# Norm steps, preparation steps and first maxima placed elsewhere in a four-layer cross-attention and expert kernel

## The edit

1. The 24 preparation steps for layer 2 are put at units 0, 1, 3, 5, 6, 8, ... 38 of layer 1's expert stage, where they stood at every second unit, 0 to 46.
2. In that stage's last six units TensorE also makes the first six maxima products of layer 2's attention, in PSUM bank 4; VectorE reads each one unit later, and the sixth at the head of the attention.
3. In layer 2's attention the norm steps of a slot come one or two segments later (`LAG`).
4. The last double norm of layer 2's expert stage loses its second scaling, its transpose, its copies and its low half there; they come after the first `shift` and the first scores of layer 3's attention. Each of the twelve maxima products there, and the first shift, get filler products behind or beside them.
5. In layer 3's attention the norm steps lie at other heads, statistics apart from the residual, and each scaling is cut into two halves at neighbouring heads.

```diff
-        def dve_scale(dve, m, second=False):
+        def dve_scale(dve, m, second=False, parts=range(QT)):
...
-            for j in range(QT):
+            for j in parts:
                 last = nc.vector.tensor_scalar(xn[:, j, :], src[:, j, :], mv[:, j, 0:1], rstd[:, j:j + 1],
                                                ALU.subtract, ALU.mult)
-            last.then_inc(out_, 1)
+            if j == QT - 1:
+                last.then_inc(out_, 1)
...
-        STEPS2 = {2 * k: k for k in range(24)}
+        STEPS2 = {5 * k // 3: k for k in range(24)}
...
+        LAG = {1: (2, 3, 5, 6), 2: (3, 4, 7, 7)}
...
+        EARLY2 = 6
+
+        def max_bank(l, b, j):
+
+            return 4 if l == 2 and b == 0 and j < EARLY2 else j % max_banks(l, b)
...
(pe_attn3)
+            pe_keep_clock(pe, 4, spare=3)
             pe_shift(pe, s, 0)
+            pe_keep_clock(pe, 2, spare=3)
             for u in range(3):
                 scores(u)
+            pe_norm(pe, norm_behind(B - 1))
...
-                if h == 6:
+                if h == 9:
                     if b == B - 1:
                         pe.wait_ge(F[3]["c"], 1)
                     pe_norm(pe, norm3(b))
...
(pe_dense; act_dense, dve_dense and pool_dense likewise with LAG[l][2], [0], [3])
-            for j in range(12):
+            for j in range(0 if l == 1 else EARLY2, 12):
                 pe_max(pe, l, 0, j)
...
-                if t - 3 in m:
+                if t - LAG[l][1] in m:
                     if b:
                         pe.wait_ge(done, B * 2 * l + b)
-                    pe_norm(pe, m[t - 3])
+                    pe_norm(pe, m[t - LAG[l][1]])
...
(dve_dense)
-            for j in range(12):
+            for j in range(0 if l == 1 else EARLY2 - 1, 12):
...
(pool_attn3)
-                if h == (0 if b == 0 else 4):
+                if u == 2:
+                    pool_low(pool, norm_behind(B - 1))
+                if h == (5 if b else 2):
                     pool_rstd(pool, nx)
-                if h == 2 and nx["double"]:
+                if h == 7 and nx["double"]:
                     pool_rstd(pool, nx, True)
-                if h == 10:
+                if h == 12:
                     pool_low(pool, nx)
...
(act_attn3: act_norm(norm_behind(B - 1)) at u == 2, act_norm(norm3(b)) at h == 11 instead of 8)
...
(dve_attn3)
-                if h == 0 and b == 0:
-                    dve_stats(dve, nx)
...
                     dve_res(dve, 3, s, b - 1)
+                if h == (3 if b else 0):
                     dve_stats(dve, nx)
-                if h == 1 and b == 0:
-                    dve_scale(dve, nx)
+                first = 6 if b else 3
+                if h in (first, first + 1):
+                    dve_scale(dve, nx, parts=(0, 1) if h == first else (2, 3))
+                if h == 5 and nx["double"]:
                     dve_stats(dve, nx, True)
-                if h == 3 and b == 0:
-                    dve_scale(dve, nx, True)
-                if h == 4 and b:
-                    dve_scale(dve, nx)
+                if h in (7, 8) and nx["double"]:
+                    dve_scale(dve, nx, True, (0, 1) if h == 7 else (2, 3))
...
(pe_f1, in the loop over g)
+                if g >= G1 - EARLY2:
+                    if g == G1 - EARLY2:
+                        step_taken(pe, 2, 23)
+                        pe.wait_ge(R["ml"], HB[2] + NH[2])
+                    pe_max(pe, 2, 0, g - G1 + EARLY2)
...
(dve_f1, after add(g - 3))
+                if g > G1 - EARLY2:
+                    dve_max(dve, 2, 0, g - 1 - G1 + EARLY2)
...
(pe_f2, before the last two pe_down2)
-            pe_norm(pe, norm_behind(B - 1))
(act_f2, end)
-            act_norm(act, norm_behind(B - 1))
(dve_f2)
-                if u == 8 and nx["double"]:
+                if u == 8 and nx["double"] and b < B - 1:
                     dve_scale(dve, nx, True)
(pool_f2, end)
-            pool_low(pool, norm_behind(B - 1))
...
(the order of stages, i == 3)
                         dve_shift(dve, L[i], 0, NH[i], 12)
+                        dve_scale(dve, norm_behind(B - 1), True)
...
                             pe_max(pe, i, 0, j)
+                            pe_keep_clock(pe, 1, spare=3)
```

More of the change, by code:

```diff
@@ L732, in pe_max @@
                 pe.wait_ge(N["xh"], turn_of(2 * l, b) + 1)
-            nb = max_banks(l, b)
+            nb = 1 if max_bank(l, b, j) == 4 else max_banks(l, b)
             if j >= nb:
@@ L736, in pe_max @@
             xq = xh[:, b, 128 * q:128 * q + 128]
-            o = bank(j % nb, n * KC)
+            o = bank(max_bank(l, b, j), n * KC)
             last = nc.tensor.matmul(o, xq, Mh[:, b, h0:h0 + n, :].rearrange("p h k -> p (h k)"), start=True, stop=l != 1)
@@ L751, in dve_max @@
             dve.wait_ge(s["mxp"], b * 12 + j + 1)
-            nc.vector.tensor_reduce(mx[:, q, h0:h0 + n], bank(j % max_banks(l, b), n * KC).rearrange("p (h k) -> p h k", h=n),
+            nc.vector.tensor_reduce(mx[:, q, h0:h0 + n], bank(max_bank(l, b, j), n * KC).rearrange("p (h k) -> p h k", h=n),
                                     AX, ALU.max).then_inc(s["mx"], 1)
@@ L967, in act_dense @@
                         copy_out(b - 1)
-                    if t - 5 in m:
-                        act_norm(act, m[t - 5])
+                    if t - LAG[l][2] in m:
+                        act_norm(act, m[t - LAG[l][2]])
                     if t == 8 and b < B - 1:
@@ L999, in dve_dense @@
                         dve_max(dve, l, b + 1, j)
-                    if t - 2 in m:
-                        dve_scale(dve, m[t - 2])
+                    if t - LAG[l][0] in m:
+                        dve_scale(dve, m[t - LAG[l][0]])
                     if t == 1 and b:
@@ L1030, in pool_dense @@
                         pool_low(pool, norm_ahead(l))
[L1031 to L1034, removed]
+                    if t - LAG[l][0] in m:
+                        pool_rstd(pool, m[t - LAG[l][0]])
+                    if t - LAG[l][3] in m:
+                        pool_low(pool, m[t - LAG[l][3]])
         def pe_shift(pe, s, b):
@@ L1113, in act_attn3 @@
                 act_exp(act, s, 0, u, KC, src=bank(2 + u % 3, S, KC))
+                if u == 2:
+                    act_norm(act, norm_behind(B - 1))
+                if h == 11:
+                    act_norm(act, norm3(b))
                 if h >= 11:
@@ L1117, in act_attn3 @@
                     copy_out(b * 8 + h - 3)
-                if h == 8:
-                    act_norm(act, norm3(b))
                 if h == 7 and b == B - 1:
```

## The program it belongs to

```python
x = x + _L0_xattn_ref(ctx_1024, _layernorm(x), mask, ...)
x = x + _L0_ffn_ref(_layernorm(x), ...)
x = x + _L1_xattn_ref(_layernorm(x), ctx_1024, ctx_1024, mask, ...)   # 16 heads of 8
x = x + _L1_ffn_ref(_layernorm(x), ...)     # shared 512 hidden, 8 experts of 128, top 2
x = x + _L2_xattn_ref(_layernorm(x), ctx_1024, ...)                   # 16 heads of 8
x = x + _L2_ffn_ref(_layernorm(x), ...)     # 8 experts and a shared one
x = x + _L3_xattn_ref(_layernorm(x), ctx_1024, ...)                   # own layernorm inside, 16 heads of 64
x = x + _L3_ffn_ref(_layernorm(x), ...)     # 16 experts, top 6
...
def _L3_xattn_ref(x, context, ln_gamma, ln_beta, w_q, w_kv, w_out, b_out, gate):
    xn = _layernorm(x, ln_gamma, ln_beta)
    q = (xn @ w_q).reshape(B, SQ, NUM_HEADS, DIM_HEAD)
    kv = context @ w_kv
    ...
    scores = jnp.einsum('bqhd,bkhd->bhqk', q * SCALE, k)
    attn = jax.nn.softmax(scores, axis=-1)
    out = jnp.einsum('bhqk,bkhd->bqhd', attn, v).reshape(B, SQ, INNER)
    out = out @ w_out + b_out
    return out * jnp.tanh(gate[0])
```

## Where the time went without the edit

| | before |
|---|---|
| time, median of 3 | 1309.27 us |
| the profiled execution | 1307.21 us, its span 1305.4 us |
| TensorE busy | 1087.1 us (83%) |
| VectorE busy | 855.9 us (66%) |
| ScalarE busy | 739.7 us (57%) |
| GpSimd busy | 689.0 us (53%) |
| the chain that ended last | PE 57%, DVE 22%, POOL 8%, issue 7%, ACT 5% |

### One profiled run, no edit

One profiled execution on the slowest core, in us unless ns is written; L12 is line 12 of the kernel. 1 busy time (PEld: TensorE's weight loads), 2 busy tenths in 40 slices (PEclk: granted clock), 3 DMA queues, 4 the chain that ended last, 5 costly groups with the idle time before them and its releaser, 6 DMA issues.

```text
span 1305.4 us, 26314 instructions
## 1 busy us (share of the span) xinstructions
PE 1087.1 (83%) x10021; PEld 691.4 (53%) x10150; DVE 855.9 (66%) x2193; ACT 739.7 (57%) x1501; POOL 689.0 (53%) x688
## 2 busy tenths in 40 slices
PE   4478988989996899999798987779888969888876
PEld 2235555555654454555465644445555537666765
DVE  3666766767634896445378865558878764664697
ACT  3246665756674642444576646656776746555455
POOL 2246555655685531545376766624454545554366
PEclk9789998999997899999799999988998979989988
DMA  4000100000002100000000000010000000000000
GB/s 164 0 2 18 33 12 23 18 17 18 24 27 39 41 2 1 2 1 1 15 1 1 2 2 2 2 33 1 1 1 1 2 1 1 2 2 1 2 10 26
DMA packets 9352, 17.80 MB, mean 14 GB/s; under 512 B 5004, under 2 KB 5730, under 8 KB 8892
## 3 DMA queue, kind: packets, MB, share of 16 engines
q1 hardware_dynamic: 9228, 16.12, 4.4%
HBM read 14.52 MB, written 1.05 MB: 12 GB/s over the span
## 4 chain that ended last, share of the span: by engine, by line
PE 57%; DVE 22%; POOL 8%; issue 7%; ACT 5%; SPq 1%; DMA 0%; POOLq 0%; another core or an unknown queue 0%; DVEq 0%; ACTq 0%
DVE xn L267 3%; PE ps L1060 3%; PE ps L309 3%; POOL P L1098 3%; PE ps L2161 3%; DVE mx L1277 2%; PE ps L2151 2%; PE ps L2152 2%; PE ps L2150 2%; PE ps L1340 2%; PE ps L738 2%; PE ps L1268 2%; PE ps L1342 2%; DVE mx L752 2%; POOL work L2450 2%
## 5 line engine op out<-in xcount | busy, mean ns | idle before, releaser
L1098 POOL TENSOR_TENSOR P<-P 128x512 bf16<-128x512 f32 (+1 forms) x304 | 354.4, 1179 | 237.9 <-ACT P L1081 236.1
L1078 ACT ACTIVATE P<-ps 128x512 bf16<-128x512 f32 (+1 forms) x272 | 161.5, 594 | 85.1 <-PE ps L886 34.8
L1081 ACT ACTIVATE P<-ps 128x512 f32<-128x512 f32 (+1 forms) x272 | 161.8, 595 | 21.2 <-POOL P L1098 21.0
L1277 DVE TENSOR_REDUCE mx<-ps 128x1 f32<-128x589 f32 x128 | 96.6, 767 | 74.7 <-PE ps L1271 73.0
L752 DVE TENSOR_REDUCE mx<-ps 128x6 f32<-128x462 f32 x144 | 79.9, 579 | 55.0 <-PE ps L742 32.6
L2360 POOL TENSOR_SCALAR work<-work 128x512 f32<-128x512 f32 x36 | 35.0, 971 | 97.4 <-DVE work L2318 97.4
L2027 POOL TENSOR_TENSOR work<-work 128x512 bf16<-128x512 f32 x48 | 55.8, 1162 | 46.7 <-ACT work L2000 46.4
L267 DVE TENSOR_SCALAR xn<-x,mv,rstd 128x128 f32<-128x128 f32 x128 | 67.2, 585 | 17.1 <-POOL rstd L283 17.1
L281 POOL TENSOR_TENSOR veps<-mv,epst 128x4 f32<-128x4 f32 x40 | 8.0, 199 | 113.4 <-DVE mv L257 113.4
L1268 PE MATMUL ps<-work,xh 128*128 128x512 bf16 x123 | 48.9, 400 | 21.6 <-DVE mx L1277 11.2
L2398 PE MATMUL ps<-fh,xh 128*128 128x128 bf16 x256 | 49.8, 235 | 15.7 <-DVE x L2527 13.1
(11 more groups left out here) (445 smaller groups left out, 3882.3 us busy)
## 6 DMA issues: line engine op xcount, KB each, us to landing
work<-in_fw SPq DMA_DIRECT2D x12, 503.0 KB, 3.5
pw<-in_pw SPq DMA_DIRECT2D x1, 2240.0 KB, 9.4
attn<-in_selB SPq DMA_DIRECT2D x4, 308.0 KB, 3.7
x<-in_x SPq DMA_DIRECT2D x1, 1024.0 KB, 5.1
attn<-in_g SPq DMA_DIRECT2D x1, 1024.0 KB
out_x<-x SPq DMA_DIRECT2D x4, 256.0 KB, 2.2
attn<-in_g SPq DMA_DIRECT2D x1, 512.0 KB
V<-in_selA SPq DMA_DIRECT2D x1, 308.0 KB, 3.3
```

What stands on the lines that cost most here:

```text
L1078: nc.scalar.activation(Ph[n % 3][0:rows, :], src, ACT.Exp, **kw)
L1081: nc.scalar.activation(Pf[n % 2][0:rows, :], src, ACT.Exp, **kw).then_inc(s["ex"], 1)
L1098: nc.gpsimd.tensor_tensor(Pl[n % 3][0:rows, :], Pf[n % 2][0:rows, :], Ph[n % 3][0:rows, :], ALU.subtract).then_inc(s["pl"], 1)
L1277: nc.vector.tensor_reduce(mx[:, q, h:h + 1], ps[:, p:p + 512 + KC], AX, ALU.max).then_inc(L[0]["mx"], 1)
```

## Timing with the edit

The edit saved 0.79% of the run time.

The changed kernel takes 1297.88 us (median of 4 runs, 1295.67 to 1300.29) against 1309.37 us before (median of 4 runs, 1307.53 to 1309.81). The ratio is 0.9921, 95% interval 0.9907 to 0.9934: by the ratio 10.3 us less, by the medians 11.5 us. The profiled execution took 1300.29 us, span 1298.5 us.

The account below looks back on a forecast made before the run. TensorE was taken to bound layer 1's expert stage, a bare VectorE run the head of layer 2's attention. Terms 1.5 + 1 + 5.4 + 2.4 = 10.3 us, from 1309.3 to 1299.0 us, range 1293.0 to 1304.5.

Parts of the forecast that it names:

- the norm inside layer 3's attention: Inside the last attention, one normalization holds VectorE 3.81 us; halves over two heads save about 0.8 us in three batches, 2.4 us.
- The passage into the last attention: Layer 2's experts into layer 3's attention: without the normalization in front, maxima start 4.5 us sooner; net with fillers 5.4 us.
- The filler products: Head of the last attention: they keep the clock up, nine score products issue about 0.2 us sooner each, 1.9 us.
- The moved norm: First heads of the last attention: the normalization that now falls there gives back about 1 us.
- Layer 1's expert stage: Its tail and layer 2's attention head: 1.5 us from five maxima leaving VectorE's run, perhaps 1 us from a preparation-free tail.
- moving preparation steps is neutral: Layer 1's expert stage: earlier units cost nothing, since a step waits only for ScalarE's copy, done within one unit.
- The rival: Layer 1's experts: eight neighbouring preparation pairs each stall TensorE 2 us, 16 us, about 1315 us; chance of slower 0.04.
- The later norm steps of layer 2's attention: Layer 2's attention: norm steps placed later there count as zero.

## Afterwards

### Why the prediction was right, and where it missed

The prediction was 1299.0 us; measured were 1297.88 us. The summed gain of 10.3 us is what the ratio shows, but that is in part luck: one term was put far too low, and undone one by one the parts cost 14.9 us and not 10.3.

**Main cause.** The largest part of the gain, by what the traces show at each place, is the placement of norm steps inside layer 3's attention, above all the cutting of each scaling into two halves. With these steps alone put back the kernel took 1304.91 us, 7.1 us more than the changed one by the ratios, and the trace has all of it in that attention (169.42 us against 162.50 us). With the new heads kept and only the scalings made whole again it took 1307.04 us. With halves at the old heads it took 1301.48 us. Most of the 6.9 us is TensorE's clock: the same products keep TensorE busy for 142.5 us instead of 148.8 us, at 1.00 in all four stretches instead of 0.90, 0.92, 0.96 and 1.00, while the time in which it is not busy is nearly the same (20.0 and 20.6 us). The waits did not go away, they came in smaller pieces. At one norm (third stretch) they were 2.19 and 1.00 us with the steps put back, and are 1.32, 0.67 and 1.04 us in the changed kernel. That the shorter pieces are what keeps the clock up is read from these rows; no run changes the clock alone. The second part is the passage into that attention: with the last double norm put back in front of the down products the kernel took 1303.33 us, 6.7 us more, of which the trace has 3.9 us at the place.

**The term that was mis-sized: the norm inside layer 3's attention, put at 0.8 us in each of three batches, 2.4 us.** It measured 7.1 us by time and 6.9 us by trace. The prediction took the 3.81 us for the length of VectorE's own work. But most of it is waiting: a scaling takes 0.33 us alone and 1.17 us while GpSimd subtracts, and all four fell into a row of GpSimd's subtractions. Three things were not counted. First, TensorE waits for the maximum behind the single piece: 1.00 to 1.13 us at the old head, 2.41 us at the new one, none at the old head with halves. With halves at the old heads the four stretches are 3.9 us shorter, of which 2.6 us is time in which TensorE was not busy. Second, the clock: the same wait of 2.41 us cost 1.4 us in a stretch where the clock stayed up and 3.7 us in one where it fell to 0.92. Third, the other heads: at the old ones residual and statistics stood together, and TensorE waited 2.19 us behind them, ahead of any scaling; halves alone leave that wait, and clocks of 0.90 to 0.96 in three stretches. New heads and halves together give 1.00 throughout and bring another 3.0 us: 5.0 us less busy time against 2.0 us more waiting. New heads without halves bring nothing (171.55 us against 169.42 us).

**The passage into the last attention, put at 5.4 us, as the larger part.** Its mechanism was right. The maxima were to start 4.5 us sooner, though by the prediction's own figures (sixteen products from 1044.6 us in 2.2 us, against 3.56 us from 1048.41 us) it would be 5.2 us; and by the traces it is the second part and not the larger one. With the norm put back in front, the trace is 3.9 us longer at that place. VectorE's multiply ahead of the last down products takes 1.80 us beside GpSimd's additions where 0.68 us is usual in this trace, which is enough for the missing 0.6 us, though no run tests it. The filler products were put at 1.9 us, and the trace without them is 2.7 us longer; the times alone do not part that from zero. The moved norm was to give back 1 us in the first heads and gives back 0.3 us: its four scalings took 3.44 us at the old place, beside GpSimd's additions, and take 1.11 us at the new one. The time with the norm put back was 6.7 us more than the changed kernel's, of which 2.2 us in the trace is clock lost later in stretches where no step differs.

**Layer 1's expert stage, put at 2.5 us.** With the preparation steps and the first maxima put back the time is 1.8 us more. That moving preparation steps is neutral where TensorE is full did not hold to the letter: the tail became 3.9 us shorter (31.57 to 27.62 us), more than forecast, and the two batches ahead of it paid 2.0 us. The rival, a stall of 2 us at each of eight neighbouring pairs of preparation steps, did not come: it would be 16 us, and over the whole stage the changed places are 1.9 us shorter than the old ones.

**The later norm steps of layer 2's attention, put at zero.** Without them the time is 1295.62 us, 0.7 us less by the ratios, not to be told from zero. The two traces alone would have misled here: that attention looks 5 us longer after the change, and the expert stage behind it 3 us shorter, and both are mostly places at which the clock dips. In the run with only layer 1's steps and maxima put back the later norm steps were still in, and that attention was 3.3 us shorter than in the changed kernel.

**What does not add up.** Undone one by one the parts cost 7.1 + 6.7 + 1.8 - 0.7 = 14.9 us, and together they bring 10.3 us by the ratio. The intervals of these four ratios reach 1.2 to 2.7 us to each side, that of the whole change 1.8 us, and each undone part also moves dips of the clock in later stretches, as the 2.2 us above. How much of the 4.6 us is either was not settled. Nor was it tried which of the moved steps (statistics, root, transpose) brings the 3 us that the other heads, and the halves in the first batch, add.

### What to carry to other kernels

When two engines that slow each other share a pipeline, cut the side work into pieces and let the engine do its main work in between; the worth of it is not the length of the piece but the waits that it sets off in the engines behind, and the clock of the stretch after them. Here the same four scalings in one piece cost 4.7 us more than in halves at one pair of heads and 8.5 us more at another. Where a wait of TensorE comes ahead of dense work, take the reason for the wait away first and fill what remains, and look at the clock in the stretch behind. Look at which wait ended before the suspect started: the longest wait near the scaling here belonged to the work ahead of it. And compare stretches between common events in several traces of nearly equal kernels before believing a difference of a few microseconds: here an equal stretch at equal clock mostly repeated to 0.1 us, and one at another clock did not.

### What the runs showed of the hardware

- VectorE's 128x128 f32 scaling from SBUF to SBUF takes 0.33 us, or 1.17 us in the median of sixteen that mostly lay beside GpSimd's subtractions of 1.15 us; a maximum that it reads from PSUM kept its 0.63 us in the midst of five such subtractions (at 1157.43 us of the changed kernel).
- The granted clock of a stretch often, but not always, repeats from kernel to kernel. One stretch of layer 2's attention took 23.42 or 23.43 us at 0.93 in six kernels, and 21.89 us at 1.00 with the same instructions in the kernel whose expert stage ahead of it was put back. But the second batch of layer 1's experts took 30.46 or 30.47 us at 1.00 in six kernels, and 31.96 us at 0.95 in a seventh that is equal up to there.
- A wait of TensorE of 2.41 us in the midst of an attention left the granted clock of its stretch at 1.00 once and went with 0.92 another time, in one and the same kernel; the stretches were 1.4 and 3.7 us longer than with a wait of about 1.05 us.
- Filler products behind each maximum cost nothing where VectorE sets the pace: twelve maxima took 6.52 us with them, and the stretch was 0.28 us longer without.
